# The last feed-forward of a vision tower in float32: its 192 input features split 128 + 64 instead of 96 + 96

### What does this kernel compute?

```python
xt = layernorm(h).reshape(-1, 192)                     # 1024 tokens
probs = softmax(xt @ router_w.T)                       # 16 experts
topk_w, topk_idx = top_k(probs, 8)
comb = topk_w / sum(topk_w), scattered to (T, 16)
for e in range(16):                                    # 8 of width 128, 8 of width 256: 3072 in all
    hid = gelu(xt @ w1[:, off:off + wd])               # tanh form
    out = out + comb[:, e:e + 1] * (hid @ w2[off:off + wd, :])
h = h + out
```

### What was edited?

In L3, `w1` and the router's weights are laid out like those of L2. The first 128 features fill all 128 rows of a weight tile. Of the 64 features left, the weights of the even chunks lie on rows 0 to 63 and those of the odd chunks on rows 64 to 127. The norm writes features 128 to 191 twice, so that both halves of the rows of `xT` hold them (ScalarE makes the copy, the transposes are 128 wide). `first` goes by pairs of chunks: two matmuls of 128 rows, one for each chunk of the pair, and then two of 64 rows, one on each half of the rows. It waits for both banks of the pair at once.

```diff
-    k.w1s = [sb("w1_0", [P, 2 * FF])]
-    k.w1 = [k.w1s[0][0:CH].rearrange("p (c n) -> p c n", c=2)]
+    k.w1 = [sb("w1_0", [P, SPLIT])]
...
-        for m in range(FC):
-            g = (r * units + u) * FC + m
-            pe.wait_ge(k.hid_step, g + 1)
-            for c in range(2):
-                mm = pe.matmul(k.bank[(u * FC + m) % 4][:], k.w1[s][:, c, m * P:(m + 1) * P],
-                               k.xT[:, c, n * HALF:(n + 1) * HALF], start=(c == 0), stop=(c == 1))
-            mm.then_inc(k.l1_done, 1)
+        cols = slice(n * HALF, (n + 1) * HALF)
+        for m in range(0, FC, 2):
+            pe.wait_ge(k.hid_step, (r * units + u) * FC + m + 2)
+            pair = [k.bank[(u * FC + m + o) % 4][:] for o in range(2)]
+            for o in range(2):
+                pe.matmul(pair[o], k.w1[s][:, (m + o) * P:(m + o + 1) * P], k.xTs[:, 0, cols], start=True, stop=False)
+            for o in range(2):
+                half = slice(o * REST, (o + 1) * REST)
+                pe.matmul(pair[o], k.w1[s][half, FF + m // 2 * P:FF + (m // 2 + 1) * P], k.xTs[half, 1, cols],
+                          start=False, stop=True).then_inc(k.l1_done, 1)
...
-                    k.w1.append(tensor(st, "w1_1", [CH, 2, FF]))
+                    k.w1.append(tensor(st, "w1_1", [P, SPLIT]))
...
-                        norm_phase(k, k.h, 1e-5,
+                        norm_phase(k, k.h, 1e-5, split=True,
                                    loads=expert_slots(lambda e: a["l3_w1"][e], lambda e: a["l3_w2"][e], None))
-                        router_phase(k, 16, 8, "top", k.before[2], False, False)
+                        router_phase(k, 16, 8, "top", k.before[2], False, False, split=True)
...
-    a["l3_wr"] = k_major(i["L3_ffn_router_w"][np.array(order)].T)
+    a["l3_wr"] = split_rows(i["L3_ffn_router_w"][np.array(order)].T)
...
-    a["l3_w1"] = np.stack([k_major(w1[:, p * FF:(p + 1) * FF]) for p in range(4)])
+    a["l3_w1"] = np.stack([split_columns(w1[:, p * FF:(p + 1) * FF], P) for p in range(4)])
```

More of the change, by code:

```diff
@@ L1994, in first @@
                     for o in range(2):
-                        pe.matmul(banks[o], k.w1s[0][:, (m + o) * P:(m + o + 1) * P], k.xTs[:, 0, cols],
+                        pe.matmul(banks[o], k.w1[0][:, (m + o) * P:(m + o + 1) * P], k.xTs[:, 0, cols],
                                   start=True, stop=False)
                     for o in range(2):
-                        pe.matmul(banks[o], k.w1s[0][halves[o], FF + m // 2 * P:FF + (m // 2 + 1) * P],
+                        pe.matmul(banks[o], k.w1[0][halves[o], FF + m // 2 * P:FF + (m // 2 + 1) * P],
                                   k.xTs[halves[o], 1, cols], start=False, stop=True).then_inc(k.l1_done, 1)
@@ L2178, in build @@
             two.qkv = tensor(st, "t5_qkv", [P, 3, SPLIT])
-            one.wi, two.wi = tensor(st, "t5_wi", [P, SPLIT]), k.w1s[0][:, 0:SPLIT]
+            one.wi, two.wi = tensor(st, "t5_wi", [P, SPLIT]), k.w1[0][:]
             one.wo2, two.wo2 = tensor(st, "t5_wo2", [P, FC, DIM]), k.w2[0]
@@ L2245, in build @@
                                        loads=[(k.bias[:], a[f"l{level}_bo"]),
-                                              ((k.wrs if level == 2 else k.wr)[:], a[f"l{level}_wr"])]
+                                              (k.wrs[:], a[f"l{level}_wr"])]
                                        + ([(k.bout[:], a["l2_b2"])] if level == 2 else []))
```

### What does the profiler show before the change?

The page is one execution under the profiler, slowest core; times in us unless marked ns, Lnnn a source line. Parts: engine busy times, 40 slices in busy tenths (PEclk is TensorE's granted clock), DMA queues, the critical chain, the costliest instruction groups (busy, mean ns, idle before and its releaser), DMA issues. The chain is left out here.

```text
span 1817.7 us, 35567 instructions
## 1 busy us (share of the span) xinstructions
PE 1431.2 (79%) x14426; PEld 1136.1 (62%) x14426; DVE 648.7 (36%) x1668; ACT 467.2 (26%) x1226; POOL 460.4 (25%) x597
## 2 busy tenths in 40 slices
PE   5469743999987699589998769948735995876998
PEld 5255422788775489478877549934525995453766
DVE  3444652333232122233333222244551223463334
ACT  0420331333332011133333211113201332321121
POOL 0000461222221434222222143412324442230000
PEclk8778856999877899799998788979557998856999
DMA  4010006000000464400000047413015453010000
GB/s 119 0 27 12 5 1 228 2 2 2 2 2 2 166 214 125 122 18 2 2 3 2 1 160 234 133 53 111 3 75 184 146 173 116 8 55 4 27 27 17
DMA packets 57392, 117.44 MB, mean 65 GB/s; under 512 B 16656, under 2 KB 43540, under 8 KB 52400
## 3 DMA queue, kind: packets, MB, share of 16 engines
q1 hardware_dynamic: 40144, 60.38, 11.1%
q0 software_dynamic: 17088, 54.81, 8.6%
HBM read 140.33 MB, written 24.87 MB: 91 GB/s over the span
## 5 line engine op out<-in xcount | busy, mean ns | idle before, releaser
L1774 PE MATMUL bank<-t_wo,t_ctx 128*128 128x192 f32 x384 | 95.7, 416 | 29.0 <-ACT t_xa L1785 27.0
L1774 PEld LDWEIGHTS bank<-t_wo,t_ctx 128*128 128x128 f32 x384 | 86.6, 251 | 30.4 <-ACT t_ctx L1835 30.1
L1296 PE MATMUL bank<-xT,w 96*128 96x512 f32 x192 | 86.8, 611 | 15.5 <-ACTq L1350 15.5
L1149 PE MATMUL bank<-t_ew,t_hg 128*128 128x192 f32 x552 | 97.2, 327 | 0.0
L1389 DVE SCALAR_TENSOR_TENSOR h<-bank,cw,h 128x192 f32<-128x192 f32 x128 | 53.5, 418 | 100.3 <-PE bank L1312 83.8
L1149 PEld LDWEIGHTS bank<-t_ew,t_hg 128*128 128x128 f32 x552 | 88.7, 190 | 0.2
L329 PE MATMUL bank<-ident,rows 128*96 128x128 f32 x112 | 25.2, 418 | 77.1 <-DVE rows L312 77.1
L1181 ACT ACTIVATE t_hg<-bank 128x384 f32<-128x384 f32 x92 | 40.1, 488 | 173.2 <-PE bank L1137 140.3
L1177 ACT ACTIVATE l_hg<-bank,l_ew 128x128 f32<-128x128 f32 x186 | 51.4, 375 | 121.1 <-PE bank L1137 89.5
L1035 POOL DMA_INDIRECT t_ew<-in_t_moe,source x46 | 46.7, 1014 | 138.7 <-DVE t_og L1217 132.1
L1133 PE MATMUL bank<-t_xgT,t_ew 128*128 128x128 f32 x552 | 74.8, 289 | 4.2 <-DVE t_xgT L1208 3.3
(11 more groups left out here) (329 smaller groups left out, 3052.8 us busy)
## 6 DMA issues: line engine op xcount, KB each, us to landing
rows_in<-blank SPq DMA_DIRECT2D x2, 2967.0 KB
t_xg<-rows_in SPq DMA_DIRECT2D x46, 129.0 KB
wA<-in_t_wqkv SPq DMA_DIRECT2D x9, 576.0 KB
t_wo<-in_t_wo SPq DMA_DIRECT2D x9, 576.0 KB
t_qkv<-in_t_wqkv SPq DMA_DIRECT2D x9, 576.0 KB
w<-in_l_w SPq DMA_DIRECT2D x8, 576.0 KB, 5.3
rows_in<-blank SPq DMA_DIRECT2D x1, 3999.0 KB
l_xg<-rows_in SPq DMA_DIRECT2D x31, 129.0 KB
```

The lines of the kernel that those rows point to most:

```text
L1149: mm = pe.matmul(k.bank[6 + b % 2][:, 0:DIM], k.hg[b % 2][:, m, :], w[:, SPLIT + m * DIM:SPLIT + (m + 1) * DIM], start=(m == 0), stop=(m = ...
L1296: mm = pe.matmul(k.bank[(u * FC + m) % 4][:], k.w1[s][:, c, m * P:(m + 1) * P], k.xT[:, c, n * HALF:(n + 1) * HALF], start=(c == 0), stop= ...
L1774: mm = pe.matmul(turn_bank[:, 0:DIM], buf.ctx[a % 2][:, m, :], layer(a).wo[:, m, :], start=(m == 0), stop=(m == FC - 1))
```

### How long did it take before?

| | |
|---|---|
| median of 3 runs | 1823.77 us (1822.48 to 1829.81) |
| profiled execution | 1819.51 us, its span 1817.7 us |
| mean granted TensorE clock | 0.837 |
| PE busy over the span | 1431.2 us (79%) |
| DVE busy, ACT busy | 648.7 us (36%), 467.2 us (26%) |
| last feed-forward in the trace | its first matmul starts at 1660.0 us |

### Faster or slower?

Run time went down by 0.72%.

The changed kernel takes 1811.36 us (median of 8 runs, 1808.11 to 1815.5) against 1824.08 us before (8 runs), a ratio of 0.9928 with a 95% interval from 0.9911 to 0.9944. The medians differ by 12.7 us, in the forecast direction, but 1811.36 us lies above the forecast range of 1797 to 1809 us.

A forecast was written before the change was run, and what follows sets the result against it. TensorE was taken to bound the last feed-forward: 1823.8 us, less 21.7 us in the first layer, plus 0.8 us for the norm's copies and later gelu, gives 1802.9 us; predicted 1803 us, range 1797 to 1809 us.

The forecast's parts named there:

- TensorE sets the pace, and time taken from it comes off the end: L3's feed-forward: TensorE is busy 20.00 of 20 us, so time taken from its matmuls comes off the end one for one.
- The two halves of the rows run beside each other: First layer of L3's feed-forward: 64-row matmuls on different halves overlap, so a pair costs what one costs.
- Four slots become three: First layer of L3's feed-forward: streamed columns set the price, so 86.8 us becomes 65.1 us, 21.7 us less.
- The norm's copies: L3's norm: extra ScalarE copies, which the transposes wait for, cost 0.5 to 1 us together with the later first gelu.
- The later first gelu: L3's feed-forward: the first gelu comes later, costing 0.5 to 1 us together with the norm's copies.
- The other side of the forecast: First layer: each half waits for its weight load, keeping 86.8 us, about 1824.6 us in all; within 0.5% had chance 0.05.

The follow-up runs named there:

- The two comparisons of all runs: The changed kernel against the kernel before, both unaltered, measured twice: ratio 0.9928 at first, then 0.9952 on one other chip.

### Why was the prediction wrong in size and right in direction?

**The main cause.** The first layer gained about half of the forecast (11.2 us in place of 21.7 us) because TensorE loses 0.20 us each time it goes from 128-row to 64-row matmuls or back, and the new order does that six times in each of the eight units, 48 x 0.20 = 9.6 us. The same changes of shape cost another 1.65 us in the router ahead of it. A unit is one group of 768 hidden columns on one half of the tokens, first and second layer together. The trace after the change shows it as pieces: four 128-row instructions of 512 columns take 1.72 us behind other 128-row ones and 1.91 us behind 64-row ones, and four 64-row instructions, two by two beside each other, take 1.06 us where two slots of 0.429 us are 0.86 us. With the middle pair of each unit turned round, so that a unit has four switches and not six, and all else the same, a unit fell from 16.72 to 16.32 us: 0.20 us for each switch taken away. The weight load is what shows: in a run of equal shapes it lies under the matmul ahead, and at a switch, in either direction, it starts only with the new group's first matmul. From 96 to 128 rows, the step from the first layer to the second in the kernel before, it still lies under the matmul ahead, the starts stay 0.43 us apart, and nothing is lost. The Trainium skill says of the modes with 128 rows and with 64 rows to a tile, in "TensorEngine Tiling (Array Packing)", Key Properties: "Changing tiling mode (not just tile) drains the TensorE". By that rule every change between the two costs time and a change of tile within a mode costs none; the trace agrees, with 0.20 us at each change and none between the two halves.

**TensorE sets the pace, and time taken from it comes off the end: right.** It was busy 20.00 of 20 us in the windows after too. VectorE stayed at 53.5 us for the stage, and ScalarE was busy for 28.5 us of it. A unit went from 18.10 to 16.72 us, and eight of them give 11.0 us.

**The two halves of the rows run beside each other: right.** With both 64-row matmuls put on rows 0 to 63 a unit took 19.27 us, 2.55 us more, which is six slots of 0.43 us, and the kernel took 1832.13 us, more than before the change.

**"Four slots become three", from 86.8 to 65.1 us: this step failed.** The overlap it rests on was right and the term was mis-sized: it put the changes of row count at nothing. 75.6 us were measured, 11.2 us saved and not 21.7 us. The 48 changes are 9.6 us of the shortfall. The other 1 us or so is the price of a slot, 0.452 us in the prediction, with the first unit's slots at the lower clock in it, and 0.429 us at a granted clock of 1.00: 48 slots saved are 20.6 us. The prediction took from the shared feed-forward, which has the same pattern, only the ratio of its two groups (13.5 to 26.6 us). The groups' own prices, 0.554 us for a 128-row instruction and 0.281 us for a 64-row one, were read and not used. They give 96 x 0.554 + 96 x 0.281 = 80.2 us, a gain of 6.6 us. Both groups carry their switches, so their ratio hides what their sum shows. 80.2 us is too much, as the first 2.9 us of each of that stage's two passes ran at a granted clock of 0.50. Where it ran at 1.00, two chunks took 1.92 + 1.06 us from start to start. Three such pairs and the second layer's 7.80 us are 16.7 us, the unit that was measured, so the trace of the kernel before held the answer.

**The norm's copies, 0.5 to 1 us, and nothing for the router: wrong part, and too little.** From the last addition of the attention to the router's first matmul it took 11.8 and 12.3 us in two traces before, 12.4 and 12.9 us in two after, and 11.1 to 12.6 us in the four variants with the same norm. Of this, 2.1 to 3.9 us is TensorE's wait right ahead of the router, which differs between runs of the same code; the rest is 8.9 us in both traces before and 8.8 to 9.0 us in all after, so the copies cost nothing that can be told. The later first gelu cost nothing either: TensorE was busy for 136.0 of the 136.1 us from the first to the last matmul's start. The router did cost: 6.98 us before and 8.63 us after at a granted clock of 0.50 in both, 1.65 us for the alternation of 128 and 64 rows. With its second matmul on all 128 rows, the lower half against zero weights, it fell to 5.71 us at a clock of 0.62, and its matmuls then started 0.213 us apart at 0.50, exactly as in the kernel before. The profile before held the warning in L2's router, which already had the 128 + 64 form and took 7.99 us, where L3's took 6.11 us.

**The other side of the forecast, that the 64-row pairs take turns: did not happen,** as the 1.06 us of a pair's four instructions show.

**The sum with the terms as measured** is 11.0 us less in the units and 1.65 us more in the router, 9.4 us less. The rest of what the two pairs of traces show differs between traces of the same code. The first unit had the lower clock for 6.7 and 5.8 us before and 3.0 us in both after, which is 1.8 and 1.4 us less. The stretch from the attention's last addition to the first matmul was 3.1 and 2.3 us longer in all, the router's 1.65 us included. The end, from the start of the last matmul, was 1.6 us longer in both, but it was short again in two variants. By their own lengths in the traces, these stages account for 8.2 and 8.5 us. The two comparisons of all runs gave 13.1 us by the ratio (10.2 to 16.2; 12.7 us by the medians) and 8.7 us (5.1 to 12.2; 9.8 us by the medians). The second agrees with the sum and the first is above it. Placing the tiles at their old addresses gave 1813.4 us, which neither shows nor excludes a small effect of them. What is left, 4 to 5 us in one comparison and about 1 us or less in the other, was not assigned to a cause; stages with unchanged code scatter by as much (940.3 and 944.8 us for the T5 layers in two traces of the kernel before).

### What carries over to other kernels?

With a contraction of 192, splitting it 128 + 64 and placing the rests of two output chunks on both halves of the rows saves a slot in four (0.86 us for every two chunks of float32 with 512 columns, at a granted clock of 1.00), but it costs 0.20 us for each change between 128 and 64 rows, 0.40 us for the same two chunks: group the shapes, and let neighbouring groups meet at equal shapes (128 64 | 64 128), as far as banks allow. Where the 64-row matmuls have no partner on the other half, as in the router, the split saves nothing and the switches are paid on top; 96 + 96, or zero padding to 128 + 128, is cheaper (0.213 us a matmul at a granted clock of 0.50 for both, 0.27 us on average with the switches). When another stage of the kernel already has the new pattern, take its price per instruction, not the ratio of its parts, and look at the clock it ran at.

### What did the runs show of the hardware that was not expected?

- A change between 128-row and 64-row matmuls costs 0.20 us at a granted clock of 1.00 (2.4 GHz) with 512 streamed columns, in both directions, in two parts of about 0.10 us: one before the first matmul of the new shape (0.52 us between starts, not 0.43 us) and one behind it (0.53 us). At 0.50 (1.2 GHz) it costs 0.30 us (starts 0.99 and 1.01 us apart, not 0.85 us), and 0.11 us with the router's 16 columns (0.30 and 0.235 us, not 0.213 us). A change from 96 to 128 rows costs nothing, and neither do two 64-row tiles on different halves next to each other.
- A weight load runs ahead under a matmul of the same shape, also across the waits for banks, and under a 96-row matmul it does so for a 128-row one. It does not between 128 and 64 rows.
- The first unit of the feed-forward ran at the lower clock (0.50, 1.2 GHz) for 6.7 and 5.8 us in the two traces before and for 3.0 us in both traces after. It was 4.1, 5.1 and 5.9 us in three variants of the changed kernel, and 19.4 us in the run with both 64-row matmuls on the same rows. Ahead of it TensorE had been idle for 15.5 us in all of them. What sets the length was not found. The last case alone made its stage some 6 us longer than expected.
- The time from the start of the last matmul to the end of the program was 8.7 us in four traces (both of the kernel before, and two variants) and 10.2 to 10.4 us in four (both of the changed kernel, and two variants). The difference is in the last store, which took 3.8 us to land in the first four and 5.3 to 5.5 us in the others. One of the two short variants has the changed kernel's feed-forward unaltered, so that code alone does not decide it.
